# A two-block vision tower: normalised rows of three norms moved from VectorE to GpSimd, first transfers in pieces, engine orders rearranged

**Profile.** How to read it: one execution, slowest core, us unless ns; L and a number is a source line. 1 busy time by engine, 2 the same in 40 slices (tenths; PEclk the granted TensorE clock), 3 DMA queues, 4 the chain that set the end, 5 groups by cost and what they waited for, 6 DMA issues and landing times.

```text
span 360.7 us, 7422 instructions
## 1 busy us (share of the span) xinstructions
PE 316.4 (88%) x2672; PEld 246.6 (68%) x2672; DVE 299.0 (83%) x824; ACT 216.2 (60%) x356; POOL 113.2 (31%) x165
## 2 busy tenths in 40 slices
PE   0499999969998989997999999998999998977765
PEld 0377878837877767675788878785886776843344
DVE  0424999997999999999797899997988889799974
ACT  1202153268754886597745456679859699586373
POOL 3211002615672442330056216236234413341000
PEclk9999999969999899999899999999999999999699
DMA  8339722200000000000000000000000000000003
GB/s 305 133 110 420 286 87 87 69 21 1 2 3 0 3 2 0 2 2 2 30 1 31 1 2 2 0 3 3 2 2 31 0 4 0 32 2 2 1 0 118
DMA packets 5028, 16.22 MB, mean 45 GB/s; under 512 B 464, under 2 KB 2688, under 8 KB 4480
## 3 DMA queue, kind: packets, MB, share of 16 engines
q1 hardware_dynamic: 4480, 14.94, 11.1%
q10 hardware_dynamic: 512, 0.80, 0.6%
HBM read 13.65 MB, written 2.10 MB: 44 GB/s over the span
## 4 chain that ended last, share of the span: by engine, by line
PE 56%; DVE 29%; ACT 6%; issue 4%; DMA 2%; POOL 1%; ACTq 0%; POOLq 0%; DVEq 0%
PE rows L593 11%; DVE o L907 10%; PE rows L574 9%; PE wide L586 8%; PE turned L676 4%; PE turned L738 4%; PE wide L601 4%; PE rows L778 3%; PE turned L580 3%; PE rows L761 3%; PE wide L761 2%; PE wide L705 2%; DMA by_part_sb<-in_by_part 2%; DVE qs L1007 2%; DVE stats L873 2%
## 5 line engine op out<-in xcount | busy, mean ns | idle before, releaser
L907 DVE SCALAR_TENSOR_TENSOR o<-v,taps,o 128x240 f32<-128x240 f32 (+14 forms) x240 | 75.1, 384 | 0.4
L593 PE MATMUL rows<-wp_sb,xT 128*128 128x256 f32 x192 | 47.0, 401 | 0.8 <-DVE h L868 0.8
L375 POOL TENSOR_TENSOR ve<-mv,eps_sb 128x2 f32<-128x2 f32 x32 | 8.8, 277 | 112.2 <-DVE mv L877 112.2
L593 PEld LDWEIGHTS rows<-wp_sb,xT 128*128 128x128 f32 x192 | 37.9, 201 | 6.4 <-issue 0.8
L405 POOL TENSOR_SCALAR att_blocks<-att,by_part_sb 128x512 f32<-128x512 f32 x32 | 23.2, 741 | 48.4 <-DVE att L969 46.2
L395 POOL TENSOR_SCALAR q_blocks<-qT,by_part_sb 128x512 f32<-128x512 f32 x32 | 25.9, 825 | 24.9 <-ACT qT L492 22.7
L586 PE MATMUL wide<-zT,mixer_sb 128*128 128x256 f32 x128 | 30.2, 383 | 0.7 <-ACT zT L441 0.7
L586 PE MATMUL wide<-zT,attn_sb 128*128 128x256 f32 x128 | 30.1, 382 | 0.4 <-ACT zT L441 0.4
L383 POOL TENSOR_TENSOR h<-h,by_row_sb 128x512 f32<-128x512 f32 x16 | 24.2, 1514 | 18.7 <-DVE z L885 18.7
L441 ACT ACTIVATE zT<-turned 128x512 f32<-128x512 f32 x24 | 14.2, 598 | 24.4 <-PE turned L580 24.2
L465 ACT ACTIVATE hid<-wide,by_part_sb 128x256 f32<-128x256 f32 x64 | 25.0, 483 | 4.2 <-PE wide L601 4.1
(11 more groups left out here) (149 smaller groups left out, 701.6 us busy)
## 6 DMA issues: line engine op xcount, KB each, us to landing
xT<-in_x SPq DMA_DIRECT2D x8, 768.0 KB, 5.4
q_blocks<-in_w_gate_up SPq DMA_DIRECT2D x2, 1024.0 KB, 8.6
out<-h SPq DMA_DIRECT2D x8, 256.0 KB, 2.2
att_blocks<-in_w_down SPq DMA_DIRECT2D x1, 1024.0 KB, 11.3
attn_sb<-in_attn SPq DMA_DIRECT2D x1, 1024.0 KB, 13.8
wp_sb<-in_w_patch SPq DMA_DIRECT2D x1, 768.0 KB, 4.6
mixer_sb<-in_mixer SPq DMA_DIRECT2D x1, 768.0 KB, 10.7
lowrank_sb<-in_lowrank SPq DMA_DIRECT2D x1, 512.0 KB, 5.2
```

Source lines behind the costliest of these rows:

```text
L593: ins = pe.matmul(bank("patch", c)[:, t * HID:(t + 1) * HID], xT[c % 2][:, k, tok(t)], wp_sb[:, k, :], start=(k == 0), stop=(k == PK - 1))
L907: ins = vec.scalar_tensor_tensor(dst[:, :, lag:], src[:, :, 0:SEQ - lag], tap_, dst[:, :, lag:], ALU.mult, ALU.add)
```

**Timings so far.**

- median of 3 runs: 361.77 us (360.69 to 362.74)
- the profiled execution, its own time: 362.49 us
- its span in the trace: 360.7 us
- granted TensorE clock, mean: 0.972 of full speed
- TensorE busy: 316.4 us (88%)
- TensorE weight loads (overlapping): 246.6 us (68%)
- VectorE busy: 299.0 us (83%)
- ScalarE busy: 216.2 us (60%)
- GpSimd busy: 113.2 us (31%)
- chain that ended last: TensorE 56%, VectorE 29%, ScalarE 6%
- VectorE, convolution (line 907): 75.1 us
- TensorE, patch projection (line 593): 47.0 us

**Computes.**

```python
h = patches(x) @ W.T + b + pos_emb                     # 768 -> 256
h = h + mixer(layernorm(h))    # silu(z @ W_uv); u * causal convolution of v with 16 taps; @ W_o
h = h + low_rank(layernorm(h)) # gelu(z @ U1 @ V1 + b1) @ U2 @ V2 + b2
h = h + attention(layernorm(h))# 16 heads of 16; relu(scores)**4, divided by its sum; @ W_proj
h = h + ternary(layernorm(h))  # rounded rows; silu(gate) * up, rounded again; @ w_down

def layernorm(x):
    return (x - mean(x)) / sqrt(var(x) + 1e-05)
```

**Patch.** The stages `z0`, `z1` and `z2` move from VectorE to GpSimd, where each stands right behind its `dev`. The patch weights go out in three pieces of two k-tiles each on SyncE's queue, and chunk 0 in three pieces on ScalarE's queue behind the small tables; the projection of chunk 0 goes by pieces, both row tiles at each k. The projection of chunk 0 stands first in TensorE's list, ahead of the taps. The by-row vectors move from ScalarE's queue to SyncE's, and the list of transfers is reordered. The small tables get a semaphore of their own for the by-partition one. The lists of TensorE, VectorE, ScalarE and GpSimd are rearranged throughout; of these the diff shows the first lines.

```diff
-        tapturn.0 tapmul.0 patch.0 patchb.0 tapturn.1 patch.1 tapmul.1 patchb.1 turn0.0 tapturn.2 patch.2
-        tapmul.2 uv.0 tapturn.3 turn0.1 tapout patchb.2 uv.1 uvb.0 uvb.1 patch.3 patchb.3 turn0.2 uv.2 uvb.2
-        patch.4 patchb.4 wo.0 wo.1 wsum patch.5 turn1.0 patchb.5 u1.0 turn1.1 in0.0 in1.0 u1.1 turn0.3 outer.0
...
+        patch.0 patchb.0 tapturn.0 patch.1 tapmul.0 patchb.1 tapturn.1 patch.2 tapmul.1 patchb.2 turn0.0
+        tapturn.2 tapmul.2 uv.0 uvb.0 tapturn.3 turn0.1 tapout uv.1 turn0.2 patch.3 patch.4 patchb.3 patchb.4
+        wo.0 uv.2 uvb.1 turn0.3 uvb.2 uvb.3 turn1.0 patch.5 u1.0 wo.1 in0.0 in1.0 turn0.4 patchb.5 uvb.4 outer.0
...
-        taprh tapstat.0 gamma tapnorm.0 tapcopy.0 tapstat.1 tapnorm.1 tapcopy.1 add0.0 mom0.0 tapstat.2 z0.0
-        tapnorm.2 add0.1 mom0.1 tapcopy.2 z0.1 tapcopy.3 taps conv0.0 conv1.0 add0.2 mom0.2 conv2.0 z0.2 conv3.0
...
+        taprh tapstat.0 gamma tapnorm.0 tapcopy.0 tapstat.1 tapnorm.1 add0.0 tapcopy.1 mom0.0 add0.1 mom0.1
+        tapstat.2 tapnorm.2 add0.2 tapcopy.2 mom0.2 tapcopy.3 taps conv0.0 conv1.0 conv2.0 conv3.0 add0.3 ou.0
+        mom0.3 conv0.1 add1.0 conv1.1 mom1.0 conv2.1 add0.4 conv3.1 mom0.4 ou.1 conv0.2 add1.1 conv1.2 mom1.1
...
-        tapdev.0 tapdev.1 posb dev0.0 tapdev.2 dev0.1 dev0.2 dev0.3 dev0.4 dev1.0 dev1.1 bias1.0 bias1.1 dev0.5
...
+        tapdev.0 tapdev.1 posb dev0.0 z0.0 dev0.1 tapdev.2 z0.1 dev0.2 z0.2 dev0.3 z0.3 dev1.0 z1.0 bias1.0
+        dev0.4 z0.4 dev1.1 z1.1 bias1.1 dev0.5 z0.5 dev2.0 dev1.2 z2.0 z1.2 bias2.0 bias1.2 qblkP.0 dev2.1 z2.1
+        bias2.1 qblkP.1 dev1.3 z1.3 bias1.3 ablkP.0 dev2.2 z2.2 bias2.2 dev3.0 qblkP.2 ablkP.1 dev2.3 z2.3
...
-        load.3 load.4 load.5 load.6 load.7 store.0 store.1 store.2 store.3 store.4 store.5 store.6 store.7
+        load.1 mix row2 load.2 row1 raw_g attn raw_u rank raw_d load.3 load.4 load.5 load.6 load.7 store.0
+        store.1 store.2 store.3 store.4 store.5 store.6 store.7
...
-            sp.dma_start(wp_sb[:, :, :], w_patch).then_inc(wp_landed, 16)
-            load_x(0)
-            load_x(1)
-            sp.dma_start(mixer_sb[:, :, :], mixer).then_inc(mix_landed, 16)
-            after(sp, "patchb", 0)
-            load_x(2)
-            sp.dma_start(lowrank_sb[:, :], lowrank).then_inc(mlp_landed, 16)
-            sp.dma_start(v1_sb[:, :], v1).then_inc(mlp_landed, 16)
-            for n, name in enumerate(TERNARY):
-                src = w_down if name == "down" else w_gate_up[:, n * CT * DFF:(n + 1) * CT * DFF]
-                sp.dma_start(raw[name], src).then_inc(raw_landed[n], 16)
-            sp.dma_start(attn_sb[:, :, :], attn).then_inc(attn_landed, 16)
+
+            for i in range(PK // 2):
+                sp.dma_start(wp_sb[:, 2 * i:2 * i + 2, :], w_patch[:, 2 * i:2 * i + 2, :]).then_inc(first_landed[i], 16)
             for stage, c in ORDER["SP"]:
-                if stage == "load":
-                    after(sp, "patchb", c - 2)
+                if stage == "row1":
+                    sp.dma_start(by_row_sb[:, 0:2, :], by_row[:, 0:2, :]).then_inc(posb_landed, 16)
+                elif stage == "row2":
+                    sp.dma_start(by_row_sb[:, 2:5, :], by_row[:, 2:5, :]).then_inc(by_row_landed, 16)
+                elif stage == "mix":
+                    sp.dma_start(mixer_sb[:, :, :], mixer).then_inc(mix_landed, 16)
+                elif stage == "rank":
+                    sp.dma_start(lowrank_sb[:, :], lowrank).then_inc(mlp_landed, 16)
+                    sp.dma_start(v1_sb[:, :], v1).then_inc(mlp_landed, 16)
+                elif stage in ("raw_g", "raw_u", "raw_d"):
+                    n = "gud".index(stage[-1])
+                    src = w_down if stage == "raw_d" else w_gate_up[:, n * CT * DFF:(n + 1) * CT * DFF]
+                    sp.dma_start(raw[TERNARY[n]], src).then_inc(raw_landed[n], 16)
+                elif stage == "attn":
+                    sp.dma_start(attn_sb[:, :, :], attn).then_inc(attn_landed, 16)
+                elif stage == "load":
+                    if c >= 2:
+                        after(sp, "patchb", c - 2)
                     load_x(c)
...
+                elif stage in ("z0", "z1", "z2"):
+                    k = int(stage[-1])
+                    after(pool, f"mom{k}", c)
+                    after(pool, f"dev{k}", c)
+                    if c:
+                        after(pool, f"turn{k}", c - 1)
+                    hc = h[c % HSLOTS]
+                    for t in range(TT):
+                        ins = pool.tensor_scalar(z[k][:, t, :], hc[:, t, :], mv[c][:, t, 0:1], rstd[c][:, t:t + 1],
+                                                 ALU.subtract, ALU.mult)
+                    says(ins, stage, c)
...
-            for dst, src in ((rpe_rows_sb, rpe_rows), (rpe_w_sb, rpe_w), (by_part_sb, by_part)):
-                act.dma_start(dst[:, :], src).then_inc(rpe_landed, 16)
-            act.dma_start(by_row_sb[:, 0:2, :], by_row[:, 0:2, :]).then_inc(posb_landed, 16)
-            act.dma_start(by_row_sb[:, 2:5, :], by_row[:, 2:5, :]).then_inc(by_row_landed, 16)
+            act.dma_start(rpe_rows_sb[:, :], rpe_rows).then_inc(rpe_landed, 16)
+            act.dma_start(rpe_w_sb[:, :], rpe_w).then_inc(rpe_landed, 16)
+            act.dma_start(by_part_sb[:, :], by_part).then_inc(part_landed, 16)
+            for i in range(PK // 2):
+                act.dma_start(xT[0][:, 2 * i:2 * i + 2, :], x[0, :, 2 * i:2 * i + 2, :]).then_inc(first_landed[i], 16)
...
+                elif (stage, c) in (("patch", 0), ("patchb", 0)):
+
+                    pieces = range(0, PK // 2 - 1) if stage == "patch" else range(PK // 2 - 1, PK // 2)
+                    for i in pieces:
+                        pe.wait_ge(first_landed[i], 32)
+                        for k in (2 * i, 2 * i + 1):
+                            for t in range(TT):
+                                ins = pe.matmul(bank("patch", 0)[:, t * HID:(t + 1) * HID], xT[0][:, k, tok(t)], wp_sb[:, k, :],
+                                                start=(k + t == 0), stop=(k == PK - 1 and t == TT - 1))
+                    says(ins, stage, c)
                 elif stage == "patch":
-                    if c == 0:
-                        pe.wait_ge(wp_landed, 16)
-                    pe.wait_ge(x_landed[c % 2], 16 * (c // 2 + 1))
+                    pe.wait_ge(x_landed[c % 2], 16 * ((c + 1) // 2))
                     take(stage, c)
                     patch_tile(stage, c, 0)
...
-                elif stage in ("z0", "z1", "z2"):
-                    k = int(stage[-1])
-                    after(vec, f"dev{k}", c)
-                    if c:
-                        after(vec, f"turn{k}", c - 1)
-                    for t in range(TT):
-                        ins = vec.tensor_scalar(z[k][:, t, :], hc[:, t, :], mv[c][:, t, 0:1], rstd[c][:, t:t + 1],
-                                                ALU.subtract, ALU.mult)
-                    says(ins, stage, c)
```

More of the change, by code:

```diff
@@ L53 @@
     "PE": stages("""
-        tapturn.0 tapmul.0 patch.0 patchb.0 tapturn.1 patch.1 tapmul.1 patchb.1 turn0.0 tapturn.2 patch.2
-        tapmul.2 uv.0 tapturn.3 turn0.1 tapout patchb.2 uv.1 uvb.0 uvb.1 patch.3 patchb.3 turn0.2 uv.2 uvb.2
-        patch.4 patchb.4 wo.0 wo.1 wsum patch.5 turn1.0 patchb.5 u1.0 turn1.1 in0.0 in1.0 u1.1 turn0.3 outer.0
-        in0.1 in1.1 v2.0 wo.2 outer.1 uv.3 turn2.0 v2.1 uvb.3 qkb.0 qk.0 vv.0 turn2.1 turn0.4 qkb.1 vv.1
-        scores.0 qk.1 uv.4 sums.0 turn1.2 wo.3 u1.2 powers.0 scores.1 in0.2 spread.0 sums.1 in1.2 turn1.3 uvb.4
@@ new lines @@
+        tapturn.2 tapmul.2 uv.0 uvb.0 tapturn.3 turn0.1 tapout uv.1 turn0.2 patch.3 patch.4 patchb.3 patchb.4
+        wo.0 uv.2 uvb.1 turn0.3 uvb.2 uvb.3 turn1.0 patch.5 u1.0 wo.1 in0.0 in1.0 turn0.4 patchb.5 uvb.4 outer.0
+        turn1.1 wsum uv.3 v2.0 uv.4 wo.2 u1.1 turn0.5 in0.1 in1.1 turn2.0 turn1.2 uvb.5 vv.0 qkb.0 qk.0 u1.2
+        outer.1 in0.2 v2.1 scores.0 uv.5 sums.0 wo.3 turn2.1 in1.2 qkb.1 powers.0 qk.1 outer.2 spread.0 vv.1
+        turn1.3 v2.2 scores.1 u1.3 av.0 in0.3 proj.0 in1.3 turn2.2 sums.1 powers.1 vv.2 outer.3 spread.1 qkb.2
@@ new lines @@
+        v2.3 qk.2 turn3.0 wo.4 g0.0 g1.0 g2.0 up0.0 up1.0 av.1 turn2.3 g3.0 up2.0 qkb.3 up3.0 scores.2 proj.1
+        vv.3 wo.5 turn40.0 qk.3 down0.0 turn41.0 sums.2 turn1.4 down1.0 turn3.1 u1.4 scores.3 g0.1 g1.1 g2.1
+        turn1.5 patch.6 g3.1 powers.2 patchb.6 spread.2 in0.4 up0.1 up1.1 in1.4 up2.1 up3.1 u1.5 av.2 turn0.6
+        sums.3 proj.2 uv.6 turn40.1 powers.3 outer.4 turn41.1 spread.3 down0.1 down1.1 uvb.6 in0.5 v2.4 in1.5
+        patch.7 turn3.2 av.3 g0.2 g1.2 g2.2 g3.2 up0.2 patchb.7 turn2.4 outer.5 up1.2 up2.2 qkb.4 v2.5 up3.2
@@ new lines @@
+        turn0.7 qk.4 wo.6 uv.7 vv.4 scores.4 proj.3 turn2.5 sums.4 qkb.5 powers.4 turn1.6 uvb.7 qk.5 u1.6
+        spread.4 in0.6 in1.6 vv.5 wo.7 scores.5 av.4 turn40.2 sums.5 turn41.2 proj.4 turn1.7 turn3.3 powers.5
```

(69 more changed lines are left out.)

**Forecast.** It took TensorE and VectorE together to bound the middle, a late first projection the head and VectorE the tail; 361.8 less 4 (head), 4 (middle) and 3 (tail) gave 351 us, range 341 to 362.

**After the run.** Slower: a run takes 3.5% more time than it did.

The changed kernel takes 372.62 us (median of 4 runs, 371.66 to 372.95) against 361.23 us before in the same comparison: 1.035 times the time, with a 95% interval of 1.031 to 1.040. It is slower by 11.4 us.

What follows compares the result with a forecast made beforehand.

Steps and rivals of the forecast that it cites:

- about 0.41 us for each of the 48 halves, 20 us: Normalised rows on GpSimd: priced from its tensor_scalar on 128x512 in 825 ns, 20 us added to an engine busy 113.
- The other side: Slower case: half of 24 transposes lose 0.7 us behind GpSimd's q_blocks, 8 us in all, 366 us; chance of slower 0.16.
- Head, 4 us: Start of the kernel: first projection some 6 us earlier, part given back, 4 us gained.
- the estimated 8: Head: the first projection was to start near 8 us, where it had started at 14.78 us.
- this give-back: Head: position rows queue behind chunk 2 and the first add needs them, so part of the 6 us is lost.
- Middle, 4 us: Middle, bound by TensorE and VectorE: rows off VectorE gain 4 us, limited by TensorE's gaps.
- tail, 3 us: Tail, 320 to 340 us: no such rows there, but VectorE reaches it with less left over, 3 us gained.
- the full 18.9 us: VectorE: the work in normalised rows that the change was to take off it, 18.9 us.

**Why the prediction was wrong.**

It forecast 351 us, range 341 to 362, and 372.6 us were measured. The main cause: a row instruction, which makes the normalised rows of 128 tokens, takes 1.40 us on the mean on GpSimd, where VectorE took 0.44, and TensorE's transposes wait for it, 20.0 us in all where it was 3.3. With the subtraction left out of the row instruction in the changed kernel and nothing else touched, an instruction took 0.58 us, TensorE waited 4.4 us and the time was 358.3 us, 14.3 us less. With the row stages alone moved to GpSimd in the kernel before, all other orders and the transfers as they were, the time was 372.4 us, against 360.3 before.

- **The step that failed: "about 0.41 us for each of the 48 halves, 20 us" on GpSimd.** They came to 66.9 us. The 0.41 was half the duration of the `q_blocks` line (the masked blocks of attention), which has the same operation name and engine, but multiplies by a column and by 1.0. One kernel with a form for each norm gave medians of 0.51 us for that form, 0.64 for two columns multiplied, and 1.16 with a subtraction. The name of an operation in a row was taken for its cost; the two arithmetic operations inside it, which the diff shows, were not compared. No row of the kernel before had a subtraction on GpSimd, so the price could not be read there. Its additions did not show it either: they add two tensors, in 0.71 us for 128x256 and 1.51 for 128x512. Because the row was priced like VectorE's, the sum had no term for the wait of the transposes.
- The Trainium skill, "GPSIMD Engine Reference", section "Engine selection", advises VectorE for elementwise work, calls GpSimd about twice as slow with two inputs and "roughly line-rate" with one. The trace roughly agrees for the multiplication by a column (a median of 0.51 us, against 0.41 for VectorE's row with its subtraction) and disagrees for the row with a subtraction, which has one full input and takes 1.24 us by the median, three times VectorE's 0.41.
- **The other side was named, with the wrong release.** The prediction had transposes waiting behind GpSimd's in-order work, for 366 us, and blamed `q_blocks`. TensorE's wait for rows did grow, from 3.3 to 20.0 us, but the largest one, 7.19 us, stood behind two deviations and two row instructions, and not behind `q_blocks`.
- **Head, 4 us: worth nothing.** The projection began at 9.9 us, not at the estimated 8, and 4.9 us earlier than before. But the position rows, queued behind chunk 2, landed so late that the first add came at 23.25 us against 23.43. With the head of the change alone put into the kernel before, it took 360.3 us, as before. The prediction saw this give-back and counted 2 of the 6 us for it.
- **Middle, 4 us, and tail, 3 us.** With the subtraction left out, the whole change, head included, gained 2.0 us, not 11. That run still pays 0.58 us for a row instruction instead of the 0.41 assumed, so it bounds the sum only roughly; but TensorE's gaps from 40 to 320 us were 15.6 us in all before, and freeing VectorE closed few of them (with the subtraction left out they were 14.7 us in the same stretch). Nor was VectorE freed by the full 18.9 us: its busy time fell by 12.5 us there, and its convolution came to 80.3 us where it was 75.1. In the tail, from 320 us on, no row stands. From 300 us on TensorE's longest waits, before, after and with the subtraction left out, were for VectorE's gated products and rounded activations and for masked blocks, and in 320 to 340 us VectorE was busy 17.64 us with the subtraction left out, against 18.78 before.
- **The new orders are not the main cause.** With the subtraction left out they gave 358.3 us, and the move made the same loss without them. With the rows back on VectorE in these orders the kernel took 366.7 us, against 360.3 before; how much of that is the orders and how much my placing of 24 stages stays open.

The clock is not the main cause. In 80 to 120 us the granted clock was 0.87 of full speed, a mean over the two levels of 2.4 and 1.2 GHz, against 0.93 before, and after the stand of 7.19 us four transposes took 1.12 us, against 0.66 for four at 117.57 us. But with the move alone the mean clock was 0.977, no lower than before (0.972), and the loss was as large. With the subtraction left out, in the same orders, TensorE was busy 319.3 us at a mean clock of 0.971, against 320.5 at 0.954: from these two I estimate some 1.2 us for what the lower clock added to TensorE's own work in the changed kernel. What it added by way of later stages was not taken apart.

**What to carry to other kernels.**

Before work is moved to another engine, its duration there has to come from a row with the same arithmetic, not just the same operation name and engine; here the form with a subtraction took about twice as long on GpSimd as those with multiplications alone. The engine's idle share (GpSimd was busy 31% of the time) said nothing of latency: the row stage between a norm and its transpose was paid in waiting where TensorE's list had no other work ready. And an earlier start was worth only what the next thing that needs a second input, here the position rows, let through.
